# Attention's band pieces by way of DRAM, weight rounding on GpSimd, far terms behind a step's scores

### What does this kernel compute?

```python
# x: (8, 2048, 1024); 16 heads of 64; MAX_REL = 32
rel_idx = clip(pos[None, :] - pos[:, None], -32, 32) + 32
rel_k = rel_k_emb[rel_idx]; rel_v = rel_v_emb[rel_idx]
scores = (einsum('bihd,bjhd->bhij', Q, K) + einsum('bihd,ijd->bhij', Q, rel_k)) / 8
attn = softmax(scores)
ctx = einsum('bhij,bjhd->bihd', attn, V) + einsum('bhij,ijd->bihd', attn, rel_v)
x = layernorm(x + ctx @ Wo.T + b_o)
# FFN: activations rounded per row to 8 bits, weights to -1, 0, 1
wq = clip(round(w / mean(abs(w))), -1, 1) * mean(abs(w))      # for w1 and w2
h = silu(depthwise_conv3(xq @ w1q.T))
out = layernorm(x + hq @ w2q.T)
```

### Which lines change?

P's band pieces are written to a DRAM buffer `w_d` by plain transfers, both heads in one, and read back by one transposing transfer of 4 * 192 = 768 rows for each head. `pw` is then written to `u_d` as before, at group 10 of the queue's loop (before: 9), and read back at group 13 (before: 12). The rounding of weights, an instruction of ScalarE, becomes a third instruction of GpSimd's `gp_ternary`; the sum of absolute values goes from ScalarE to VectorE. The far terms `pe_f`, `pe_m`, `pe_wsum` and their copies come behind the scores of their group.

```diff
+WSLOT = 4 * WIN * 128
+        self.w_d = dt("w_d", [1, 2 * WSLOT], BF16)
         for g in range(NG):
             n, i = g // 16, g % 16
+            for hp in range(2):
+                self.k_s[g, hp] = k
+                k += 1
             if self.f_at(g):
...
-            for hp in range(2):
-                self.k_s[g, hp] = k
-                k += 1
...
-                c = 2 * len(self.bands(n // 8, u))
+                c = len(self.bands(n // 8, u))
                 a, b = (a + c, b) if i < 3 else (a, b + c)
-            if n // 8 in (0, 3):
+            if n == 24:
                 a += 2
...
         # pe_attention
             if g < NG:
+                self.pe_s2(e, g, 0)
+                self.pe_s2(e, g, 1)
+                if g + LEAD < NG:
+                    self.pe_p1(e, g + LEAD)
                 if self.f_at(g):
                     self.pe_f(e, g // 16 + 2, g % 16 - 2)
                 if self.m_at(g):
                     self.pe_m(e, g // 16 + 1)
                 if self.w_at(g):
                     self.pe_wsum(e)
-                self.pe_s2(e, g, 0)
-                self.pe_s2(e, g, 1)
-                if g + LEAD < NG:
-                    self.pe_p1(e, g + LEAD)
...
         # act_attention: act_exp and act_norm now stand ahead of act_f, act_m
-            if i % 4 == 1 and w < 64 and n >= 1:
-                self.act_abs(e, w)
-                w += 1
-            if i % 4 == 0 and self.tern_at(n, i // 4):
-                self.act_round(e, 3 * (n - W_PB - 1) + i // 4)
...
+    def dve_abs(self, e, i):
+        s = self.sem
+        e.wait_ge(s["w_in%d" % (i % 2)], 16 * (i // 2 + 1))
+        e.tensor_reduce(self.wsum[:, i:i + 1], self.wst[:, i % 2 * 1024: i % 2 * 1024 + 1024],
+                        axis=AX, op=ALU.add, apply_absolute_value=True).then_inc(s["w_abs"], 1)
...
         # dve_attention
-            if self.m_at(g):
+            if i == 14 and n + 1 < NP:
                 self.dve_mrow(e, n + 1)
...
+            if i % 4 == 2 and w < 64 and n >= 1:
+                self.dve_abs(e, w)
+                w += 1
...
         # gp_ternary
-        e.wait_ge(s["w_rnd"], i + 1)
+        c = 2 + i // 32
+        e.wait_ge(s["w_in%d" % (i % 2)], 16 * (32 + i // 2 + 1))
+        e.wait_ge(s["w_sc"], 5)
+        e.tensor_scalar(w, w, self.sw[:, c:c + 1], RND_C, ALU.mult, ALU.add).then_inc(s["w_tern"], 1)
+        e.wait_ge(s["w_tern"], 3 * i + 1)
         e.tensor_scalar(w, w, RND_C + 1.0, RND_C - 1.0, ALU.min, ALU.max).then_inc(s["w_tern"], 1)
...
         # sp_near
+        c = 2 * (16 * n + i) % NPT * 512
+        e.wait_ge(s["p2_act"], self.k_s[16 * n + i, 1] + 1)
+        for t in self.bands(b, u):
+            tt = 4 * b + t
+            r0, r1, w = (0, 128, 32) if u == tt else (96, 128, 0) if u < tt else (0, 32, 160)
+            e.dma_start(out=bass.AP(self.w_d, (t * WIN + w) * 128, [[128, r1 - r0], [WSLOT, 2], [1, 128]]),
+                        in_=self.pt[r0:r1, c:c + 1024].rearrange("p (h c) -> p h c", h=2)[:, :, t * 128:t * 128 + 128]
+                        ).then_inc(sem, 16)
...
-        for hp in range(2):
-            x = 2 * (16 * n + i) + hp
-            e.wait_ge(s["p2_act"], self.k_s[16 * n + i, hp] + 1)
-            for t in self.bands(b, u):
-                tt = 4 * b + t
-                r0, r1, w = (0, 128, 32) if u == tt else (96, 128, 0) if u < tt else (0, 32, 160)
-                o = ((n % 2 * 2 + hp) * 4 + t) * WIN + w
-                c = x % NPT * 512 + t * 128
-                e.dma_start(out=self.pw[:, o:o + r1 - r0], in_=self.pt[r0:r1, c:c + 128],
-                            transpose=True).then_inc(sem, 16)
...
+    def sp_turn(self, e, n):
         s = self.sem
         e.wait_ge(s["wta"], 16 * self.n_wta[n])
         e.wait_ge(s["wtb"], 16 * self.n_wtb[n])
+        if n >= 2:
+            e.wait_ge(s["u_out"], 32 * (n - 1))
+        for hp in range(2):
+            o = (n % 2 * 2 + hp) * 4 * WIN
+            e.dma_start(out=self.pw[:, o:o + 4 * WIN],
+                        in_=bass.AP(self.w_d, hp * WSLOT, [[128, 4 * WIN], [1, 128]]),
+                        transpose=True).then_inc(s["turn"], 16)
+
+    def sp_uout(self, e, n):
+        s = self.sem
+        e.wait_ge(s["turn"], 32 * (n + 1))
...
         # sp_attention
-            if i == 9:
+            if i == 7:
+                self.sp_turn(e, n)
+            if i == 10:
                 self.sp_uout(e, n)
-            if i == 12:
+            if i == 13:
                 self.sp_ut(e, n)
```

More of the change, by code:

```diff
@@ L309, in sp_zeros @@
                     in_=self.zrow[0:1, 0:256]).then_inc(s["z_out"], 16)
+        for hp in range(2):
+            e.dma_start(out=bass.AP(self.w_d, hp * WSLOT, [[128, 32], [1, 128]]),
+                        in_=self.zrow[0:32, 0:128]).then_inc(s["z_out"], 16)
         e.wait_ge(s["kc"], 3)
@@ L721, in act_abs @@
         e.activation(w, w, AF.Abs, accum_out=self.wsum[:, i:i + 1]).then_inc(s["w_abs"], 1)
[L723 to L730, removed]
     def act_attention(self, e):
@@ L737, in act_attention @@
         self.act_m(e, 0)
-        w = ABS_PROJ
         for g in range(NG):
             n, i = g // 16, g % 16
+            self.act_exp(e, g, 0)
+            if i == 3 and n:
+                self.act_norm(e, n - 1, 0)
+            self.act_exp(e, g, 1)
+            if i == 3 and n:
+                self.act_norm(e, n - 1, 1)
             if self.f_at(g):
@@ L748, in act_attention @@
                              scale=1.0 / (D * DH)).then_inc(s["p2_act"], 1)
[L749 to L754, removed]
-            if i % 4 == 1 and w < 64 and n >= 1:
-                self.act_abs(e, w)
-                w += 1
-            if i % 4 == 0 and self.tern_at(n, i // 4):
-                self.act_round(e, 3 * (n - W_PB - 1) + i // 4)
-        assert w == 64
         for hp in range(2):
@@ L810, in dve_attention @@
             self.dve_max(e, g)
+        w = ABS_PROJ
         for g in range(NG):
             n, i = g // 16, g % 16
-            if self.m_at(g):
+            if i == 14 and n + 1 < NP:
                 self.dve_mrow(e, n + 1)
@@ L842, in gp_attention @@
         s = self.sem
-        e.wait_ge(s["z_out"], 16 * 5)
+        e.wait_ge(s["z_out"], 16 * 7)
         for m in range(2):
@@ L885, in gp_ternary @@
         o = self.w16[:, i % 2 * 1024: i % 2 * 1024 + 1024]
-        e.wait_ge(s["w_rnd"], i + 1)
+        c = 2 + i // 32
[3 more added lines that the diff above has]
+        e.wait_ge(s["w_tern"], 3 * i + 1)
         e.tensor_scalar(w, w, RND_C + 1.0, RND_C - 1.0, ALU.min, ALU.max).then_inc(s["w_tern"], 1)
-        e.wait_ge(s["w_tern"], 2 * i + 1)
+        e.wait_ge(s["w_tern"], 3 * i + 2)
         if i >= 2:
@@ L891, in gp_ternary @@
         e.tensor_scalar(o, w, -RND_C, 1.0, ALU.add, ALU.mult).then_inc(s["w_tern"], 1)
-        e.wait_ge(s["w_tern"], 2 * i + 2)
+        e.wait_ge(s["w_tern"], 3 * i + 3)
         if i < 32:
@@ L905, in sp_wload @@
             else:
-                e.wait_ge(s["w_tern"], 2 * (i - 1))
+                e.wait_ge(s["w_tern"], 3 * (i - 1))
         elif pas:
@@ L955, in sp_near, with sp_edge @@
         sem = s["wta"] if i < 3 else s["wtb"]
-        for hp in range(2):
-            x = 2 * (16 * n + i) + hp
-            e.wait_ge(s["p2_act"], self.k_s[16 * n + i, hp] + 1)
-            for t in self.bands(b, u):
-                tt = 4 * b + t
-                r0, r1, w = (0, 128, 32) if u == tt else (96, 128, 0) if u < tt else (0, 32, 160)
-                o = ((n % 2 * 2 + hp) * 4 + t) * WIN + w
-                c = x % NPT * 512 + t * 128
-                e.dma_start(out=self.pw[:, o:o + r1 - r0], in_=self.pt[r0:r1, c:c + 128],
-                            transpose=True).then_inc(sem, 16)
-    def sp_edge(self, e, n):
-        s, b = self.sem, n // 8
-        for hp in range(2):
[L971 to L975, removed]
+        c = 2 * (16 * n + i) % NPT * 512
[6 more added lines that the diff above has]
+                        ).then_inc(sem, 16)
+    def sp_edge(self, e):
+        for hp in range(2):
+            e.dma_start(out=bass.AP(self.w_d, hp * WSLOT + (3 * WIN + 160) * 128, [[128, 32], [1, 128]]),
+                        in_=self.zrow[0:32, 0:128]).then_inc(self.sem["wta"], 16)
+    def sp_turn(self, e, n):
         s = self.sem
@@ L1023, in sp_attention @@
                     self.sp_kb(e, n + 2)
-                if n // 8 in (0, 3):
-                    self.sp_edge(e, n)
+                if n == 24:
+                    self.sp_edge(e)
             if i < len(self.near(n // 8)):
@@ L1434 @@
         v_out0 v_out1 v_out2 qm_in0 qm_in1 qm_in2 qm_in3 kb_in0 kb_in1 kb_in2 vb_in0 vb_in1
-        p2 p2_act p1 mx mm m_dve av ctx ln rc nrm f_out c_skew0 c_skew1 wta wtb u_out ut0 ut1
-        w_in0 w_in1 w_abs w_sc w_rnd w_tern w_out0 w_out1
+        p2 p2_act p1 mx mm m_dve av ctx ln rc nrm f_out c_skew0 c_skew1 wta wtb turn u_out ut0 ut1
+        w_in0 w_in1 w_abs w_sc w_tern w_out0 w_out1
```

### Where does the old version spend its time?

The page is one execution under the profiler, slowest core; times in us unless marked ns, Lnnn a source line. Parts: engine busy times, 40 slices in busy tenths (PEclk is TensorE's granted clock), DMA queues, the critical chain, the costliest instruction groups (busy, mean ns, idle before and its releaser), DMA issues.

```text
span 3030.3 us, 31710 instructions; the slowest of 8 cores (2985.5 to 3030.3 us)
## 1 busy us (share of the span) xinstructions
PE 1796.8 (59%) x8450; PEld 791.7 (26%) x8450; DVE 1431.0 (47%) x1696; ACT 1034.5 (34%) x1709; POOL 328.8 (11%) x367
## 2 busy tenths in 40 slices
PE   3793545444566546556465465565664668786866
PEld 1341212122222222222222222222222223333332
DVE  5242523322344434334344344344286777777882
ACT  0123234333444445345354454454300322222310
POOL 2000100000001212212122112121121000000000
PEclk9896677777778777777787787777876979898987
DMA  9579343333345454454454544543644001020203
GB/s 163 133 213 242 80 93 85 87 80 86 81 104 112 108 107 102 105 112 99 112 113 96 116 102 108 113 95 79 156 142 143 1 14 29 14 98 14 91 24 116
DMA packets 337234, 300.64 MB, mean 99 GB/s; under 512 B 242025, under 2 KB 287082, under 8 KB 336554
## 3 DMA queue, kind: packets, MB, share of 16 engines
q1 hardware_dynamic: 306986, 252.47, 33.2%
q0 software_dynamic: 30080, 46.15, 8.0%
HBM read 200.59 MB, written 76.09 MB: 91 GB/s over the span
## 4 chain that ended last, share of the span: by engine, by line
SPq 37%; PE 24%; DVE 15%; DMA 11%; issue 10%; ACT 3%; DVEq 0%; ACTq 0%; POOL 0%; POOLq 0%
SPq L964 27%; DMA wst<-w_in 8%; PE pss L1184 5%; PE pss L603 4%; PE pss L1201 4%; PE pss L583 3%; DVE mxc L769 2%; DVE acc L1325 2%; PE pss L434 2%; SPq L302 2%; DVE h L1303 1%; PE psc L1201 1%; ACT pt L705 1%; PE psc L626 1%; PE psm L626 1%
## 5 line engine op out<-in xcount | busy, mean ns | idle before, releaser
L769 DVE TENSOR_REDUCE mxc<-pss 128x1 f32<-128x1024 f32 x512 | 625.9, 1225 | 1110.2 <-PE pss L583 811.9
L603 PE MATMUL pss<-qm,kb 128*128 128x512 bf16 x1024 | 407.6, 435 | 798.8 <-ACT pt L705 550.0
L705 ACT ACTIVATE pt<-pss 128x512 bf16<-128x512 f32 x1024 | 570.5, 594 | 338.9 <-PE pss L603 217.5
L583 PE MATMUL pss<-kb,qm 128*128 128x512 bf16 x1024 | 376.6, 441 | 19.2 <-DMA cbuf<-f_d 14.9
L603 PEld LDWEIGHTS pss<-qm,kb 128*128 128x128 bf16 x1024 | 106.5, 105 | 1001.7 <-issue 977.1
L1184 PE MATMUL pss<-xqt,w1q 128*128 128x512 bf16 x1024 | 260.6, 413 | 104.6 <-DVE h L1303 104.6
L1251 ACT ACTIVATE h<-pss,cb,cw 128x512 f32<-128x512 f32 x128 | 98.7, 777 | 420.5 <-PE pss L1184 362.7
L1201 PE MATMUL pss<-w2s,xq 128*128 128x512 fp8e4 x768 | 218.6, 395 | 25.5 <-DVE y L1373 13.0
L626 PE MATMUL psc<-pt,vb 128*128 128x512 bf16 (+3 forms) x696 | 222.9, 369 | 0.6 <-ACT pt L705 0.5
L626 PE MATMUL psm<-pt,vb 128*128 128x512 bf16 (+3 forms) x696 | 220.7, 365 | 1.9 <-DVE qt L801 1.6
L729 ACT ACTIVATE wst<-wst,rndc,sw 128x1024 f32<-128x1024 f32 x64 | 79.1, 1236 | 372.8 <-DMA wst<-w_in 372.8
(11 more groups left out here) (154 smaller groups left out, 1956.5 us busy)
## 6 DMA issues: line engine op xcount, KB each, us to landing
wst<-w_in SPq DMA_DIRECT2D x128, 512.0 KB, 5.2
kb<-k_d SPq DMA_DIRECT2D x64, 256.0 KB, 3.9
w2s<-w2q_d SPq DMA_DIRECT2D x32, 512.0 KB, 3.6
f_d<-fbuf POOLq DMA_DIRECT2D x64, 192.0 KB, 2.8
cbuf<-f_d POOLq DMA_DIRECT2D x64, 192.0 KB, 3.7
u_d<-pw SPq DMA_DIRECT2D x64, 192.0 KB, 5.9
pw<-pt SPq DMA_TRANSPOSE x736, 2.4
xr<-x_in SPq DMA_DIRECT2D x16, 512.0 KB, 3.9
```

The source lines that it names most:

```text
L583: x = e.matmul(o[:, h * 512:h * 512 + 512], self.qm[:, q:q + 128], self.kb[:, self.kbt(m, hp) + c0:self.kbt(m, hp) + c0 + 512], start=True ...
L603: x = e.matmul(o, self.kb[:, kt:kt + 128], self.qm[:, q:q + 512], start=True, stop=not near)
L705: e.activation(self.pt[:, x % NPT * 512:x % NPT * 512 + 512], self.p2(k), AF.Exp).then_inc(s["p2_act"], 1)
L769: e.reduce_max(self.mxc[:, c:c + 1], self.pss[g % 2][:, :], axis=AX).then_inc(s["mx"], 1)
```

### What were the times without the change?

| | before |
|---|---|
| median of 3 runs | 3047.49 us (3044.06 to 3056.86) |
| profiled execution | 3031.86 us, span of the slowest core 3030.3 us |
| busy: PE, DVE, ACT, POOL | 59%, 47%, 34%, 11% |
| granted TensorE clock, mean per core | 0.795 to 0.803 |
| chain that ended last | SyncE's queue 37% (line 964 alone 27%), PE 24%, DVE 15%, DMA 11% |
| DMA engines | mean 99 GB/s; 33.2% of 16 engines' span in the hardware queue |

### Did it help?

Faster: a run takes 20.1% less time than it did.

The changed kernel takes 2434.14 us (median of 4 runs, 2430.97 to 2438.0) against 3045.77 us before (median of 4 runs as well): a ratio of 0.7992, 95% interval 0.7961 to 0.8023. In some executions of either kernel one die has a lower granted clock and takes some per cent longer; a median of times can hold such runs, a ratio leaves them out. The profiled execution took 2432.93 us; the span of its slowest core is 2431.3 us (3030.3 us before).

What follows compares the result with a forecast made beforehand. SyncE's in-order queue was taken to bound attention: 3047 less 350 (24 steps), 137 (seven steps) and 15 (first step) gives about 2545 us, range 2440 to 2670 us, chance 0.95 of faster.

Steps and rivals of the forecast that it cites:

- two long transposes like two of 512 rows: SyncE's queue: the two long transposes, priced by 512-row ones taking 4.96 us for four, hold it 2.6 us.
- a rival in which their time grows with the rows: SyncE's queue: transposes' time and landing grow with rows, 10 us more a step, about 3360 us; chance of slower 0.03.
- The queue's serial chain remains the limit, a step of about 40 us: SyncE's queue: pieces, turn, write to u, read back still set the step; 16.3 us replace 30.8 us.
- the whole cycle of 54.6 us: SyncE's queue in one attention step before: the cycle closes after about 54.6 us, some 30.8 us of it on transposes.
- 3 us of waiting for ScalarE: SyncE's queue in the new step: it now waits for ScalarE's sixth group, about 3 us.
- TensorE close under the queue: Attention step after the change: TensorE's own work comes close under the queue's limit of about 40 us.
- the turn: SyncE's queue: the two long transposes need about 3 us more until they land.
- the pieces' landing: SyncE's queue: pieces going to DRAM land later than before, about 2 us more.
- TensorE's wait of 536.8 us: Attention before: TensorE waits 536.8 us for ScalarE, which may not overwrite P before the band pieces have left.
- TensorE's work "of about 31 us a step": TensorE in attention: needs about 31 us of work per step by the page's busy share.
- The seven steps with absolute sums: First seven periods, 66.6 us each before: VectorE inherits ScalarE's weight-tile wait, shorter chain ahead; about 47 us, 137 us gained.
- worth little: Rounding on GpSimd and the far terms' new place: worth little on their own, no size given.

### Why the gain was larger than forecast

**The main cause.** Each transposing transfer held SyncE's queue for about 1.2 us whatever its rows, and 24 of them a step made the in-order queue the limit of attention. Carrying the band pieces to DRAM by 12 plain transfers and turning them in two brought 532 us when done alone (0.8253 of the time before), where the whole change brought 612 us; cutting the two long transposes into twelve short ones gave 299 us back (2732.9 us). The forecast priced two long transposes like two of 512 rows, at 2.6 us (the row that it used gives 2.48, measured 2.45), and set against this a rival in which their time grows with the rows and the kernel takes 3360 us. The price for the queue was right, and a cost that grows with the rows did not appear.

The Trainium skill, page "Advanced Engine Details and Errata", section "X-Bar Transpose (TRN2)", says that transposing transfers are as fast as regular ones. For the landing this case agrees: 768 rows (192 KB) landed in 4.3 us at the median, plain transfers of 192 KB in 5.0 to 6.5 us. For the issuing queue it differs: 1189 ns a transpose against 428 ns a plain transfer at the median, and the measurement decides here.

**"The queue's serial chain remains the limit, a step of about 40 us" failed.** The 23 steps took 37.8 us each, a gain 51 us larger in all than at the forecast 14.5 us a step, and the queue no longer set them: with the two long transposes left out of all but the first two steps, which took about 8.4 us a step off the queue ((67.5 + 69.5) / 23 + 2.45), the kernel took 2447.31 us, 0.8082 of the time before where the changed kernel takes 0.7992, so nothing was gained; without the far terms' trip to DRAM and back it took 2319.04 us, 0.767. The forecast subtracted from the whole cycle of 54.6 us as if all of it were the queue's own, and it added 3 us of waiting for ScalarE to the new one. The queue's waits of steps 8 to 31, before and after (who, for whom, us, times, longest):

```profile
SPq L989 <- DMA u_d<-pw: 123.9, 22, 6.6
SPq L1019 <- PE pss L603: 86.3, 22, 9.0
SPq L978 <- DMA pw<-pt: 34.5, 23, 2.4
```

```profile
SPq L999 <- DMA u_d<-pw: 85.6, 22, 6.4
SPq L988 <- DMA pw<-w_d: 69.5, 23, 6.1
SPq L977 <- DMA w_d<-pt: 67.5, 23, 5.4
SPq L960 <- ACT pt L710: 65.6, 42, 3.1
SPq L909 <- POOL w L894: 60.2, 21, 4.5
SPq L1030 <- PE pss L608: 14.3, 10, 2.8
```

Before, 3.8 us of each cycle (86.3 / 23) was a wait for TensorE. After, the queue waits 6.1 us a step ((65.6 + 60.2 + 14.3) / 23) for engines, which leaves 31.7 us for its own chain. That is an estimate and a low one, as such a wait also covers time in which a transfer of the queue lands: the wait for the write to `u_d` fell from 5.4 to 3.7 us a step while 2.6 us of waiting for GpSimd appeared. With the far terms ahead of the scores again the step was 37.8 us as well, the queue waited only 1.4 us a step for engines (32.7 / 23), and the same working gives 36.4 us. With twelve short transposes in place of two the queue set the step: 13.5 us more on the queue, 45.6 us a step and 0.6 us of waits for engines (14.5 / 23). So the queue is 1 to 6 us a step from being the limit again, with TensorE in front of it as it is now. The forecast did have TensorE close under the queue, but the far terms' trip through DRAM, for which TensorE waits 4.6 us a step, was no term of it. Its 3 us of waiting for ScalarE were sized well (65.6 / 23 is 2.9), but they were slack: with twelve short transposes they fell to 0.6 us. The landings were near what was forecast: the turn adds 3.0 us (69.5 / 23; forecast 3), the pieces' landing 1.4 us ((67.5 - 34.5) / 23; forecast 2).

**Why TensorE waited for ScalarE before.** The forecast said that ScalarE may not overwrite P before the pieces have left, and took TensorE's wait of 536.8 us from that. In steps 8 to 31 the rows say otherwise (the first is TensorE's wait, the others are ScalarE's):

```profile
PE pss L603 <- ACT pt L705: 442.9, 60, 19.9
ACT wst L729 <- DMA wst<-w_in: 372.8, 21, 19.5
ACT pt L705 <- DMA pw<-pt: 35.8, 8, 12.5
```

ScalarE waited for a weight tile to round, whose load stood in the queue behind the pieces, and its next exponentials stood behind the rounding; for the pieces themselves it waited 35.8 us. The queue was the cause all the same: with the pieces' new way alone the wait for these tiles was 26.0 us. With the pieces left as before and the rounding on GpSimd, ScalarE waited 382.1 us for the pieces, and a step fell only from 54.5 to 51.2 us.

**What the step is made of now.** Busy time, granted clock and DMA share of 900 to 1400 us, before and after (core, us, then busy time and instructions of PE, PEld, DVE, ACT, POOL, then clock, share, GB/s), and TensorE's waits of steps 8 to 31 after:

```profile
900.00:1400.00 500.00, 275.33 (x1426) 127.62 (x1426) 195.25 (x193) 226.12 (x391) 96.60 (x114) 0.77 0.47 106
```

```profile
900.00:1400.00 500.00, 380.14 (x2080) 179.32 (x2081) 298.37 (x289) 294.55 (x537) 189.36 (x207) 0.89 0.79 163
```

```profile
PE pss L588 <- DMA cbuf<-f_d: 105.8, 23, 8.1
PE pss L608 <- ACT pt L710: 42.7, 40, 1.6
```

TensorE's work is 28.7 us a step (380.14 / 500 x 37.8; before 30.0 us). It waits 4.6 us for the far terms (105.8 / 23) and about 4.4 us in small pieces, mostly for ScalarE and VectorE (the second row and 30.8 and 19.4 us for two copies). These are 37.7 of the 37.8 us. These rows are of core 7, the slowest. Core 0 of the same execution took 35.6 us a step (666.9 to 1485.3 us for the 23) and waited 57.0 us in these steps for the far terms, 2.5 us a step, so this wait makes nearly all of the difference between the two cores.

Without the far terms' trip to DRAM and back a step took 3.8 us less (2319.04 us in all, 0.767 of the time before), and it also took transfers away: the DMA share of 700 to 1400 us was 0.73 against 0.80. But the wait is not simply a term to subtract: with the far terms ahead of the scores it was 57.0 us in place of 105.8 us on the slowest core, with the pieces' new way alone 11.5 us, and the step was 37.8 and 37.7 us. Several chains end within a few us of each other there. That in those two kernels it was the queue that filled the gap is argued from its waits and not shown. The test without the two long transposes was not clean either: the write to `u_d` then went out with the far terms' write, both landed in 8.3 us, and the step took 38.8 us; it shows that a shorter queue chain gains nothing, not how much the queue alone would allow.

**TensorE's work "of about 31 us a step" shrank.** The forecast held it constant; it was 30.0 us and became 28.7 us. The mean granted clock of this stretch went from 0.77 to 0.89, between the two levels of 1.2 and 2.4 GHz, as the gaps of up to 19.9 us went away, and 1.3 us a step came with it. No run here changes the clock by itself, so that its rise was caused by the shorter gaps is argued and not shown.

**The seven steps with absolute sums: forecast 47 us, measured 41.8 us.** The forecast had VectorE inherit ScalarE's wait for tiles loaded at the end of the queue's chain. VectorE waited 40.1 us in all between 380 and 660 us, about 6 us a step, where ScalarE had waited 208.7 us for such tiles before. That is the second mis-sized term, 5.2 us a step or 36 us. Another 11 us came of the time before: the forecast worked out 66.6 us for each of these steps, and they took 68.2 us. The rest of the change, the rounding on GpSimd and the far terms' new place, was forecast as "worth little", and the sums' new place was given no price of its own. It had one: with the pieces' new way alone, the sums and the rounding left on ScalarE, these steps took 52.8 us, and with only the far terms put back they took 41.1 us, so moving the sums gave 77 us. For the rounding and the far terms "little" was right once the pieces had changed (37.7 against 37.8 us a step). With the pieces left as before, the rest of the change still brought 152 us (2891.65 us).

**The first step** was forecast to gain 15 us and gave 14 us; the tail gave 18 us where one more step of 14.5 us had been counted.

### What carries over to other kernels?

Price an in-order queue by the number of transfers and their kind: many small transposes can be a stage's limit while every engine looks half idle, and a plain detour through DRAM with one long transpose can be cheaper by far. When a bottleneck is relieved, do not subtract from its whole cycle: take out first the time in which it waited for the engines that it was itself holding back, and ask which other chain the new step length is next to. Such a wait can also cover a landing that comes out when the wait goes, so the rest is a lower bound of the chain and not its length. Measure the parts of such a change apart, as their gains overlap (532 and 152 us against 612 us): the wait that one part removes may have been hidden or exposed by the other.

### What did the runs show of the hardware?

A DRAM write and its return became slower when the steps came closer: the far terms' write landed in 2.8 us at the median before and in 5.0 us after, their return in 3.7 and 5.4 us, with 106 GB/s on the core before and 163 GB/s after (900 to 1400 us). The Trainium skill's "DMA: Bandwidth & Descriptors", section "Latency and other measured facts", gives 0.2 us on average and 2 us at high load for an access to this memory, and a growth with load agrees with the trace's direction. The core's own traffic is not all of it. Core 0 of the same execution moved 176 GB/s and its return landed in 4.1 us. With the two long transposes left out the slowest core moved 151 GB/s, and the write landed in 8.3 us, at the same time as another write of 192 KB that landed in 8.3 us too. So it also counts which transfers are on their way together; that these two slowed each other is read from their common start and was not tried apart.

The queue time of a transposing transfer hardly depended on its rows: 1189 ns at the median for up to 128 rows out of the core's own memory, 1233 ns for 128 rows out of DRAM, 1230 ns for 512 and 1237 ns for 768 rows.
